# Cross attention's query projection folded into the keys of a decoder-layer kernel

## The chip, the cores and the metric

The program runs on the 8 cores of one Trainium2 chip. Cores 0 to 3 lie on one die, cores 4 to 7 on the other. Each core computes one block of 128 output rows: a batch has 4 blocks of 128 tokens, there are 2 batches, and all that a block needs of its batch is computed by its own core, with no exchange between cores. The metric is the device time of the slowest core, in microseconds (us).

## The reference, cut to what matters

The layer is three residual stages, each followed by a layer norm. First comes a selective scan (a Mamba mixer), then cross attention over 77 context tokens with 16 heads of 8 channels, then a block with routed self attention and routed experts. The middle stage is the one that changes:

```
x1 = layernorm(x + mixer(x))                  # 512 tokens x 128 channels
q  = (x1  @ Wq) split in 16 heads of 8
k  = (ctx @ Wk) split in 16 heads of 8        # 77 context tokens
v  = (ctx @ Wv) split in 16 heads of 8
scores = q k^T / sqrt(8) - mask - causal      # per head: 512 x 77
x2 = layernorm(x1 + softmax(scores) v)
```

All data are 4-byte floats, apart from a few selectors and masks in bf16.

## The kernel before

Everything is one launch with a program written by hand for each engine: `pe` (TensorE), `dve` (VectorE), `act` (ScalarE), `pool` (GpSimd), `sp` (the loads). An engine goes through its own list in order, and waits on named semaphores (`s[...]`) for the others. The order of the lists is all the scheduling there is.

**The scans.** The 512 tokens are two halves (`hf` 0 and 1) of 256. Each half has 8 units, so there are 16 units `u`, each with 128 x 1024 elements. For each unit TensorE spreads B and C over the partitions (`spread_b`, L489; `spread_c`, L500), ScalarE computes the decays (`decays`, four instructions, L1305), copies the spread C out of PSUM (`c_take`, L1324) and copies the scan's last column (`carry_out`, L1317), VectorE multiplies the input (`scan_input`, L934) and scans (`scan`, L960), GpSimd multiplies states by C (`products`, L1489), and TensorE sums these products into PSUM with the identity as weights (`add_states`, L512, two matmuls of 512 columns). A 4-byte matmul shows as two instructions in the trace. In its list TensorE is three units ahead with `spread_b` and two with `spread_c`. `scan(u)` waits, among others, for the decays of `u`, for the products of `u - 2`, and for `carry_out(u - 2)`, which in ScalarE's list stands right behind `c_take(u)`.

**Cross attention's keys.** `k_diag` is a 128 x 1232 tile in SBUF, with `(head, token)` along its columns: column `(h, t)` holds the 8 channels of head `h` of key `t` and zeros in the other 120 rows. GpSimd writes it once, behind the products of unit 1 (L1472). One product of a 128-channel query with it gives the scores of all 16 heads.

**Cross attention's queries.** When a half of the mixer is done, VectorE normalises it to `x1` (`x1_norm`, L998), TensorE transposes it (`x1_transposes`, L550), ScalarE copies that to `x1T` (`x1T_take`, L1328), TensorE multiplies by `wq` (`x_query`, L555), ScalarE copies the result, scaled, to `qT` (`query_take`, L1332), and `x_scores(i)` (L604, with the mask added by L605) computes the scores of one block of 128 tokens in three chunks of 512, 512 and 208 columns. Blocks 0 and 1 are of half 0, blocks 2 and 3 of half 1. `x_scores(0)` stands behind the last unit's spreads and writes banks 0 to 2, so it also waits for `dbu_done` of all 16 units (banks 0 and 1) and for `crep_ready` of all 16 (bank 2). On ScalarE `x1T_take(0)` stands between the decays and the `c_take` of unit 15, and `query_take(0)` behind it.

**Softmax.** VectorE adds the causal mask and takes the maximum (`x_max`, L1064 and L1065), subtracts it (`x_subtract`, L1072), ScalarE takes the exponential (`x_exp`, L1359), TensorE transposes (`x_transposes`, L615), ScalarE copies (`x_take`, L1370), TensorE multiplies by the values (`x_values`, L632). The rest of the mixer's second half (`add_states` of units 13 to 15, `gated(1)` L970, `project_out(1)` L543, `x1_norm(1)`) is interleaved with blocks 0 and 1; `x_scores(2)` cannot start before `x1` of half 1 is there.

Some places in TensorE's list have a few matmuls without use (`fill`, L391) for the time in which it waits.

Of the kernel before, what the change touches and what calls it, by code (L numbers as in the profile page):

```python
# [20 lines left out]
ACT = mybir.ActivationFunctionType  # L21
AX_X = mybir.AxisListType.X

P = 128
# [78 lines left out]
def decoder_layer(nc, a, out):  # L103
    with ExitStack() as ctx:
        def sb(name, shape, dt=F32):
            return ctx.enter_context(nc.sbuf_tensor(name, shape, dt))
# [93 lines left out]
        qT = sb("qT", [P, HALVES, TH])  # L200
# [98 lines left out]
        DELTA = 3  # L299

        def out_bank(hf):
            return (3, 6)[hf]
# [7 lines left out]
        def spread_bank(g):  # L310
# [15 lines left out]
            "wout_psum", "dve_chain", "var_ready", "rstd_ready", "resid_ready", "x1_ready", "x1T_psum", "x1T_ready", "q_psum", "qT_ready",  # L326
# [53 lines left out]
        def _(pe):  # L380
# [172 lines left out]
            def x_query(hf):  # L553
                pe.wait_ge(s["x1T_ready"], hf + 1)
                pe.matmul(ps[:, out_bank(hf), 0:TH], wq[:], x1T[:, hf, :], start=True, stop=True).then_inc(s["q_psum"], 1)  # L555
# [13 lines left out]
            for u in range(UNITS):  # L569
                if u == PAIRS + 5:  # L570
                    x1_transposes(0)
                if u + 3 < UNITS:
                    spread_b(u + 3)
                if u + 2 < UNITS:
                    spread_c(u + 2)
                if u == PAIRS + 3:
                    spread_values()
                if u in (1, 2):
                    skip_term(0, u - 1)
                if u in (PAIRS + 3, PAIRS + 4):  # L580
                    skip_term(1, u - PAIRS - 3)
                if u == PAIRS + 2:
                    project_out(0)
                if u == PAIRS + 5:
                    x_query(0)
                if u < UNITS - 3:
                    add_states(u)


            def x_scores(i):  # L590
# [9 lines left out]
                pe.wait_ge(s["qT_ready"], hf + 1)  # L600
                for c in range(0, FLAT, 512):
                    w = min(512, FLAT - c)
                    at = x_bank(i) + c // 512
                    pe.matmul(ps[:, at, 0:w], qT[:, hf, P * k:P * k + P], k_diag[:, c:c + w], start=True, stop=False)  # L604
# [32 lines left out]
            def n_transposes(hf):  # L637

                pe.wait_ge(s["qT_ready"], HALVES)
# [39 lines left out]
            x_query(1)  # L679
# [573 lines left out]
        def _(act):  # L1253
# [76 lines left out]
            def query_take(hf):  # L1330
                act.wait_ge(s["q_psum"], hf + 1)
                act.activation(qT[:, hf, :], ps[:, out_bank(hf), 0:TH], ACT.Copy, scale=SCALE_X).then_inc(s["qT_ready"], 1)  # L1332
# [21 lines left out]
            query_take(0)  # L1354
# [42 lines left out]
            query_take(1)  # L1397
# [224 lines left out]
```

## Time and profile before

| | |
|---|---|
| time, median of 3 runs | 191.5 us (191.28 to 192.41) |
| the profiled execution's own time | 190.76 us |
| its span, slowest core (core 4) | 189.0 us |
| spans of the other cores | 184.4 to 187.5 us |
| TensorE matmul busy, of the slowest core's span | 157.4 us (83%) |
| VectorE busy | 124.6 us (66%) |
| ScalarE busy | 68.0 us (36%) |
| GpSimd busy | 69.8 us (37%) |

The span runs from a core's first instruction to its last; the time has some 1.8 us more. A page of the profile lists busy time by engine, the chain of work that ended last (each piece is what released the next), and groups of instructions by source line. The timeline gives each instruction's start and duration. Loads end before the scans start and play no part in what follows. The granted clock is TensorE's: 1.00 is 2.4 GHz, 0.50 is 1.2 GHz, and a value between is a stretch that had both.

### The profile page before, as it was taken

Reading aid. Unit: us, or ns where it says so; the run is one execution under the profiler, and the core shown is the slowest. Engines: PE = TensorE matmul, PEld = TensorE weight load, DVE = VectorE, ACT = ScalarE, POOL = GpSimd, SP = SyncE. Lnnn points to the kernel's source line nnn. Section 1 sums busy time; section 2 is a strip of 40 time slices with the busy share of each in tenths; the row PEclk is TensorE's granted clock in tenths of the full one; section 3 lists DMA queues with packets and bytes.
Section 4 is the critical chain, followed back from the end, with each engine's and each line's share of the span. In section 5 each row is a group of like instructions: output and inputs, shape, how many; then the busy total and the mean of one; then the engine's idle time right before and its main releaser. Section 6 shows DMA issues by size and latency. Waiting matters only on the chain.

```text
span 189.0 us, 2272 instructions; the slowest of 8 cores (184.4 to 189.0 us)
## 1 busy us (share of the span) xinstructions
PE 157.4 (83%) x788; PEld 102.7 (54%) x788; DVE 124.6 (66%) x228; ACT 68.0 (36%) x150; POOL 69.8 (37%) x65
## 2 busy tenths in 40 slices
PE   6999893858966876893899979899999999989950
PEld 5888581323422324650345857585648878936640
DVE  0373799999899999999979534925626536024363
ACT  2032878570758575513202530362020022141210
POOL 3049007998675554466530010321066200000231
PEclk9999998795899699969579999996755899999996
DMA  3999840000000000000000000000000000000000
GB/s 69 281 225 263 224 129 0 0 2 2 0 3 0 0 0 0 0 2 0 3 0 0 0 0 0 2 3 0 0 0 0 3 0 0 0 3 0 0 0 16
DMA packets 9517, 5.82 MB, mean 31 GB/s; under 512 B 840, under 2 KB 9173, under 8 KB 9506
## 3 DMA queue, kind: packets, MB, share of 16 engines
q1 hardware_dynamic: 9506, 5.68, 11.9%
q8 instruction: 6, 0.10, 0.2%
q14 instruction: 5, 0.04, 0.1%
HBM read 5.60 MB, written 0.07 MB: 30 GB/s over the span
## 4 chain that ended last, share of the span: by engine, by line
PE 52%; DVE 22%; POOL 8%; ACT 7%; issue 7%; DMA 2%; DVEq 0%; POOLq 0%; SPq 0%; ACTq 0%
DVE states L960 9%; PE ps L512 6%; PE ps L713 5%; DVE ps L934 5%; PE ps L604 5%; PE ps L720 4%; PE ps L410 4%; PE ps L632 4%; POOL prod L1489 3%; PE ps L391 3%; ACT decay L1305 3%; PE ps L403 2%; PE ps L615 2%; DMA const<-in_consts 2%; PE ps L704 2%
## 5 line engine op out<-in xcount | busy, mean ns | idle before, releaser
L512 PE MATMUL ps<-prod,const 128*128 128x512 f32 x60 | 35.1, 719 | 5.4 <-POOL prod L1489 5.3
L1489 POOL TENSOR_TENSOR prod<-states,c_rep 128x1024 f32<-128x1024 f32 x10 | 23.5, 2352 | 18.3 <-ACT c_rep L1324 10.5
L1500 POOL TENSOR_TENSOR rstd<-var_eps,minus_half 128x2 f32<-128x2 f32 (+1 forms) x6 | 3.9, 654 | 67.4 <-DVE var_eps L992 67.4
L960 DVE TENSOR_TENSOR_SCAN states<-decay,ps 128x1024 f32<-128x1024 f32 x11 | 25.1, 2286 | 1.2 <-DVE ps L942 1.0
L512 PEld LDWEIGHTS ps<-prod,const 128*128 128x128 f32 x60 | 12.6, 228 | 18.1 <-issue 10.5
L934 DVE TENSOR_TENSOR ps<-du,ps 128x1024 f32<-128x1024 f32 x16 | 19.6, 1227 | 1.0
L1305 ACT ACTIVATE decay<-delta,neg_a 128x255 f32<-128x255 f32 x44 | 18.6, 496 | 1.0 <-DVE delta L890 1.0
L391 PE MATMUL ps<-pick_bf,ident_bf 128*128 128x512 bf16 x51 | 15.9, 433 | 0.0
L1489 POOL TENSOR_TENSOR prod<-states,xT 128x1024 f32<-128x1024 f32 x5 | 11.8, 2351 | 6.9 <-DVE states L960 6.9
L489 PE MATMUL ps<-bc_parts,sel 96*128 96x256 bf16 x32 | 6.6, 289 | 9.2 <-DVE ps L934 9.2
L489 PEld LDWEIGHTS ps<-bc_parts,sel 96*128 96x128 bf16 x32 | 2.6, 101 | 20.4 <-issue 20.2
L604 PE MATMUL ps<-k_diag,qT 128*128 128x512 f32 (+1 forms) x24 | 12.3, 599 | 1.1 <-ACT qT L1332 1.1
L960 DVE TENSOR_TENSOR_SCAN states<-early,ps 128x1024 f32<-128x1024 f32 x5 | 11.4, 2287 | 1.3 <-ACT carry L1317 0.7
L1359 ACT ACTIVATE xp<-xp 128x1232 f32<-128x1232 f32 x4 | 4.9, 1230 | 19.0 <-DVE xp L1072 19.0
L713 PE MATMUL ps<-prod,w_k 128*128 128x256 f32 x32 | 10.5, 457 | 0.0
L1324 ACT ACTIVATE c_rep<-ps 128x512 f32<-128x512 f32 x11 | 6.5, 593 | 10.6 <-PE ps L500 10.5
L632 PEld LDWEIGHTS ps<-v_diag,soft 128*128 128x128 f32 (+1 forms) x80 | 9.3, 193 | 1.5 <-ACT soft L1372 1.5
L632 PE MATMUL ps<-v_diag,soft 128*128 128x27 f32 (+1 forms) x80 | 9.6, 272 | 0.5 <-ACT soft L1372 0.4
L720 PEld LDWEIGHTS ps<-w_v,prod 128*128 128x128 f32 x64 | 9.3, 210 | 0.6
L720 PE MATMUL ps<-w_v,prod 128*128 128x128 f32 x64 | 9.3, 293 | 0.0
L1179 DVE TENSOR_TENSOR prod<-nT,ps 128x512 f32<-128x512 f32 x8 | 5.4, 684 | 5.3 <-PE ps L704 5.3
L1305 ACT ACTIVATE early<-delta,neg_a 128x255 f32<-128x255 f32 x20 | 8.5, 497 | 0.0
(228 smaller groups left out, 282.8 us busy)
## 6 DMA issues: line engine op xcount, KB each, us to landing
w<-in_L_ffn_w SPq DMA_DIRECT2D x2, 512.0 KB, 8.5
early<-in_L_attn_conv_k SPq DMA_DIRECT2D x1, 512.0 KB, 5.0
w_k<-in_L_ffn_k_proj SPq DMA_DIRECT2D x1, 512.0 KB, 7.6
w_v<-in_L_ffn_v_proj SPq DMA_DIRECT2D x1, 512.0 KB, 9.4
w_q<-in_L_ffn_q_proj SPq DMA_DIRECT2D x1, 512.0 KB, 10.0
w_o<-in_L_ffn_o_proj SPq DMA_DIRECT2D x1, 512.0 KB, 8.8
xp<-in_consts SPq DMA_DIRECT2D x1, 385.0 KB
const<-in_consts SPq DMA_DIRECT2D x1, 258.0 KB, 6.8
```

The costliest lines, as they stand in the source:

```text
L391: pe.matmul(bank(at), ident_bf[:], pick_bf[:].rearrange("p k t -> p (k t)"), start=True, stop=True)
L410: mm = pe.matmul(ps[:, conv_bank(hf, g), 0:TH], conv_k[:, t, P * g:P * g + P], xsT[:, g, TH * hf + t:TH * hf + t + TH], start=(t == 0), st ...
L489: mm = pe.matmul(ps[:, u % 2, TH * i:TH * (i + 1)], sel32[:, 2 * m + i, :], bc_parts[:, hf, :], start=True, stop=True)
L512: mm = pe.matmul(bank(y_bank(hf)), ident, products_of[u][:, HV * i:HV * (i + 1), :], start=(m == 0 and i == 0), stop=(m == PAIRS - 1 and i ...
L604: pe.matmul(ps[:, at, 0:w], qT[:, hf, P * k:P * k + P], k_diag[:, c:c + w], start=True, stop=False)
L632: mm = pe.matmul(ps[:, XAV, HD1 * h0:HD1 * (h0 + HC)], xpT[i % 2][0:rows, j, :], v_diag[0:rows, j, :], start=(j == 0), stop=True, skip_gro ...
L713: mk = pe.matmul(ps[:, K_BANKS[hf], 0:TH], w_k[:, e, :], xe[:, g % 4, i, :], start=(e == 0), stop=(e == E - 1), skip_group_check=True)
L720: mv_ = pe.matmul(ps[:, V_BANKS[hf], P * k:P * (k + 1)], xe[:, g % 4, i, P * k:P * k + P], w_v[:, e, :], start=(e == 0 and k == 0), stop=( ...
L934: dve.tensor_tensor(d_bu.rearrange("p (n h) t -> p n h t", n=2), du[:, hf].unsqueeze(1).to_broadcast([P, 2, HV, TH]), halves_of(u % 2).uns ...
L960: dve.tensor_tensor_scan(states[:, u % 2].rearrange("p q t -> p (q t)"), decay[u % 3].rearrange("p q t -> p (q t)"), d_bu.rearrange("p q t ...
L1305: act.activation(decay[u % 3][:, q, 1:], delta[:, hf, h, 1:], ACT.Exp, scale=neg_a[:, h, n:n + 1]).then_inc(s["decay_ready"], 1)
L1489: pool.tensor_tensor(products_of[u].rearrange("p (n h) t -> p n h t", n=2), states[:, u % 2].rearrange("p (n h) t -> p n h t", n=2), c_rep ...
```

## The change

`scores = (x1 Wq) Kdiag = x1 (Wq Kdiag)`. Instead of projecting each half of `x1` by `Wq`, the kernel multiplies `Wq` and `k_diag` once, early in the scans, writes the scaled result back over `k_diag` in place, and takes the scores from `x1T` directly.

- The new `key_scores(c)` on TensorE, c = 0, 1, 2, multiplies one chunk of 512, 512 and 208 columns. It stands in units 3, 4 and 5, behind `spread_c(u + 2)` and ahead of `add_states(u)`. It uses bank 7, so chunk c waits until chunk c - 1 has been copied.
- The new `key_take(c)` on ScalarE copies the chunk over `k_diag`, scaled. It stands at the end of units 5, 6 and 7.
- `x_query` and `query_take` are gone for both halves, and the tile `qT` with them. `x_scores` waits for `x1T_ready` and for the three chunks instead.
- `Wq` is handed over transposed, since it is now the stationary side of a product with `k_diag`.

```diff
+        WQK = 7
...
-            def x_query(hf):
-                pe.wait_ge(s["x1T_ready"], hf + 1)
-                pe.matmul(ps[:, out_bank(hf), 0:TH], wq[:], x1T[:, hf, :], start=True, stop=True).then_inc(s["q_psum"], 1)
+            def key_scores(c):
+
+                if c:
+                    pe.wait_ge(s["wqk_ready"], c)
+                else:
+                    pe.wait_ge(s["kdiag_ready"], 1)
+                    pe.wait_ge(s["e_ready"], HV * HALVES)
+                w = min(512, FLAT - 512 * c)
+                pe.matmul(ps[:, WQK, 0:w], wq[:], k_diag[:, 512 * c:512 * c + w], start=True, stop=True).then_inc(s["wqk_psum"], 1)
...
                 if u in (1, 2):
                     skip_term(0, u - 1)
+                if u in (3, 4, 5):
+                    key_scores(u - 3)
...
-                if u == PAIRS + 5:
-                    x_query(0)
                 if u < UNITS - 3:
                     add_states(u)
...
-                pe.wait_ge(s["qT_ready"], hf + 1)
+                pe.wait_ge(s["x1T_ready"], hf + 1)
+                pe.wait_ge(s["wqk_ready"], -(-FLAT // 512))
...
-                    pe.matmul(ps[:, at, 0:w], qT[:, hf, P * k:P * k + P], k_diag[:, c:c + w], start=True, stop=False)
+                    pe.matmul(ps[:, at, 0:w], x1T[:, hf, P * k:P * k + P], k_diag[:, c:c + w], start=True, stop=False)
...
             def n_transposes(hf):
-                pe.wait_ge(s["qT_ready"], HALVES)
+                pe.wait_ge(s["x1T_ready"], HALVES)
...
             x1_transposes(1)
-            x_query(1)
             x_scores(2)
...
-            def query_take(hf):
-                act.wait_ge(s["q_psum"], hf + 1)
-                act.activation(qT[:, hf, :], ps[:, out_bank(hf), 0:TH], ACT.Copy, scale=SCALE_X).then_inc(s["qT_ready"], 1)
+            def key_take(c):
+                w = min(512, FLAT - 512 * c)
+                act.wait_ge(s["wqk_psum"], c + 1)
+                act.activation(k_diag[:, 512 * c:512 * c + w], ps[:, WQK, 0:w], ACT.Copy, scale=SCALE_X).then_inc(s["wqk_ready"], 1)
...
                 if u == 3:
                     dt_log(1)
-            query_take(0)
+                if u in (5, 6, 7):
+                    key_take(u - 5)
...
             x1T_take(1)
-            query_take(1)
             x_exp(2)
...
-        value = np.ascontiguousarray(inputs[name])
+        value = np.ascontiguousarray(np.asarray(inputs[name]).T if name == "L0_xattn_Wq" else inputs[name])
```

## Rows read from the trace of the kernel before

**Rows 1.** The page: busy time by engine, and the chain that ended last.

```profile
PE 157.4 (83%) x788; PEld 102.7 (54%) x788; DVE 124.6 (66%) x228; ACT 68.0 (36%) x150; POOL 69.8 (37%) x65
...
PE 52%; DVE 22%; POOL 8%; ACT 7%; issue 7%; DMA 2%; DVEq 0%; POOLq 0%; SPq 0%; ACTq 0%
```

**Rows 2.** Spans and mean granted clock, the slowest core and another one.

```profile
core 0: 186.5 us, clock 0.914
...
core 4: 189.0 us, clock 0.883
```

**Rows 3.** The chain, 88 to 122 us, core 4: start, duration, what.

```profile
90.71 1.24 PE ps L555 x2
91.97 0.39 ACT qT L1332
92.36 0.14 issue
92.50 2.05 PE ps L604 x2
...
98.59 0.86 PE ps L604 x2
...
111.22 0.04 issue
111.26 0.71 PE ps L555 x2
...
112.53 1.10 PE ps L604 x2
```

**Rows 4.** Timeline, 84 to 128 us, core 4; in brackets idle time before and its releaser.

```profile
90.70 0.60 ACT L1324 ACTIVATE c_rep<-ps 128x512 f32<-128x512 f32 x1
...
96.12 0.25 DVE L1030 RECIPROCAL gates<-gate_s 128x16 f32<-128x16 f32 x1
...
97.53 1.44 DVE L1064 TENSOR_TENSOR late<-ps,const 128x1232 f32<-128x1232 f32 x1 [1.17 <-PE ps L605]
...
105.33 0.69 DVE L970 TENSOR_TENSOR gT<-zT,ps 128x512 f32<-128x512 f32 x1 [0.58 <-PE ps L512]
```

**Rows 5.** Timeline of VectorE on core 7, 95 to 97.8 us.

```profile
96.78 1.44 DVE L1064 TENSOR_TENSOR late<-ps,const 128x1232 f32<-128x1232 f32 x1
```

**Rows 6.** Timeline of TensorE on core 4, 46.5 to 57.6 us.

```profile
47.08 0.64 PE L500 MATMUL ps<-bc_parts,sel 96*128 96x256 bf16 x2
47.51 2.67 PE L512 MATMUL ps<-prod,const 128*128 128x512 f32 x4
...
50.24 0.38 PE L500 MATMUL ps<-bc_parts,sel 96*128 96x256 bf16 x2
```

**Rows 7.** The same stretch on ScalarE, core 4.

```profile
50.66 0.60 ACT L1324 ACTIVATE c_rep<-ps 128x512 f32<-128x512 f32 x1 [0.62 <-PE ps L500]
51.15 0.20 ACT L1317 ACTIVATE carry<-states 128x4 f32<-128x4 f32 x1
51.25 1.69 ACT L1305 ACTIVATE decay<-delta,neg_a 128x255 f32<-128x255 f32 x4
```

**Rows 8.** The same stretch on VectorE, core 4: the scans of units 5 and 6.

```profile
48.58 2.29 DVE L960 TENSOR_TENSOR_SCAN states<-early,ps 128x1024 f32<-128x1024 f32 x1 [0.67 <-ACT carry L1317]
...
52.23 2.29 DVE L960 TENSOR_TENSOR_SCAN states<-decay,ps 128x1024 f32<-128x1024 f32 x1
```

**Rows 9.** The same stretch on core 1: carry of unit 4, scan of unit 6.

```profile
49.95 0.20 ACT L1317 ACTIVATE carry<-states 128x4 f32<-128x4 f32 x1
...
52.36 2.29 DVE L960 TENSOR_TENSOR_SCAN states<-decay,ps 128x1024 f32<-128x1024 f32 x1
```

**Rows 10.** Stretches, core 4: width, busy by engine, then the granted clock.

```profile
48.00:54.00 6.00, 5.58 (x18) 2.32 (x17) 5.29 (x3) 5.01 (x14) 3.76 (x2) 0.91 0.01 3
...
96.00:98.00 2.00, 2.00 (x7) 1.01 (x6) 0.80 (x3) 0.00 (x0) 0.00 (x0) 0.78 0.00 0
...
136.00:148.00 12.00, 11.45 (x39) 7.38 (x38) 6.06 (x27) 1.57 (x4) 7.46 (x12) 0.50 0.00 0
```

**Rows 11.** The last of these stretches on core 0.

```profile
136.00:148.00 12.00, 10.14 (x52) 7.40 (x51) 7.87 (x33) 1.57 (x4) 7.44 (x12) 0.86 0.00 1
```

More of the change, by code:

```diff
@@ L199, in decoder_layer @@
         mask_parts = sb("mask_parts", [96, FLAT], BF16)
-        qT = sb("qT", [P, HALVES, TH])
         xp = sb("xp", [P, 2, FLAT])
@@ L325, in decoder_layer @@
             "dbu_done", "seeded", "first_ready", "carried_ready", "decay_ready", "scan_done", "carry_done", "crep_ready", "prod_done", "sum_done", "g_ready",
-            "wout_psum", "dve_chain", "var_ready", "rstd_ready", "resid_ready", "x1_ready", "x1T_psum", "x1T_ready", "q_psum", "qT_ready",
+            "wout_psum", "dve_chain", "var_ready", "rstd_ready", "resid_ready", "x1_ready", "x1T_psum", "x1T_ready", "wqk_psum", "wqk_ready",
             "ctxT_psum", "ctxT_ready", "kv_psum", "kv_ready", "vrep_psum", "kdiag_ready", "vdiag_ready", "vone_ready",
```

## The prediction

> **What bounds the kernel now.** I read the page first: the chain that ended last is 52% TensorE and 22% VectorE [rows 1]. An average is no answer here, so I followed the chain in order of time. In the scans it is VectorE's: one scan of 2.29 us and one multiplication per unit, with TensorE and ScalarE working ahead. From 89.8 us to the end of cross attention it is mostly TensorE's, with small copies of ScalarE between. Both projections stand in it, one for each half of x1 [rows 3]. Then I read the timeline around the two ends of the change: what else the first scores wait for [rows 4], whether VectorE would follow if TensorE came sooner [rows 4, 5], and how late TensorE's list is where the new products go in [rows 6 to 9]. Last come the granted clock and its differences between cores [rows 2, 10, 11].
>
> **Removed, first half of x1.** The projection starts at 90.71 and takes 1.24 us at 1.2 GHz, its copy takes 0.39, and the scores start at 92.50, with 0.14 us from the copy's end to that start [rows 3]. The gain isn't the whole 1.79 us from 90.71 to 92.50. The scores also write bank 2, and ScalarE copies the last C out of it from 90.70 to 91.30 [rows 4]. That copy becomes the last wait. With the same 0.14 us behind it (taken from the row, not reasoned), the scores start at 91.44: 1.06 us sooner.
>
> What of this reaches the end depends on the clock. In the two microseconds from 96.00 the granted clock is 0.78 [rows 10]. A share f at 0.5 and the rest at 1.00 gives 1 - 0.5 f = 0.78, so f = 0.44: TensorE is at 1.2 GHz up to about 96.88, and at 2.4 GHz behind it. It is busy without a gap from 92.50 on. I take the rise to come at the same time after the change, because TensorE is busy from 91.44 on instead, and the projection that fills 90.71 to 91.95 now goes. Then the 1.06 us are added at the low clock and are worth half as much at the high one: 0.53 us. If the rise comes sooner with the work, the gain is the full 1.06; if it comes later by the 1.24 us of the projection, 0.62 of it is lost again and the gain is -0.09. Both ends stay in the range.
>
> Beside this row I weigh the Trainium skill, "TensorE: Matmul & The Clock Gate", section "What's actually happening": the throttled clock is the default, and activity is what releases it. By that rule the projection, useless as work, was useful as activity, and taking it out could delay the rise. This speaks against the change; the trace shows a rise some 6 us behind the projection's start, and can't tell whether the projection had a part in it.
>
> Does VectorE follow? Before its first maximum it is idle for 1.17 us, its own list being done at 96.37 [rows 4]. So it can take the scores up to 1.16 us sooner there, and the 0.53 fits. From 97.53 to `gated(1)` at 105.33 it works 7.2 us and waits 0.58 us for TensorE [rows 4], so from there TensorE's time decides as well. On core 7 VectorE goes into its first maximum without idle time [rows 5]: that core can gain only the second wait, some 0.6 us. So 0.53 holds on both kinds of core.
>
> **Removed, second half of x1.** The projection starts at 111.26, directly on ScalarE's copy of x1T; its 0.71 us (2.4 GHz), the copy of qT and the hand-overs take until 112.53, when the scores of block 2 start [rows 3]. Nothing else is late there: bank 2 and bank 0 have been free since the copies of block 0's weights, and no new copy takes the wait. A projection starts 0.04 us behind its copy and scores start 0.14 us behind theirs [rows 3], so the start moves to 111.22 + 0.14 = 111.36, 1.17 us sooner. Everything from there to the norm is one chain (scores, values, maximum, subtraction, exponential), and none of it waits for a load, so the 1.17 us stay. A core that runs this stretch at 1.2 GHz gains 0.5 us more, since its projection is 1.24 us long.
>
> **Added, TensorE in the scans.** Three products of 4-byte data. A product of 512 columns is 0.86 us at 2.4 GHz [rows 3], so 1.72 at 1.2; one of 208 columns is 208/512 of that, 0.35 and 0.70. Together 2.07 us to 4.14 us. TensorE has that time in the scans; the question is who waits behind the first one. It goes in between `spread_c` of unit 5, which ends at 47.72, and the sums of unit 3 from 47.51 (the starts overlap) [rows 6]. Behind those sums are the spreads for unit 6 at 50.24. Behind them ScalarE copies C at 50.66, having waited 0.62 us for them, and behind this copy stands the carry of unit 4, at 51.15 for 0.20 us [rows 7], without which the scan of unit 6 can't start; it started at 52.23 [rows 8]. So the slack is 52.23 - 51.35 = 0.88 us, less a hand-over between engines, for which I take the 0.14 us of the chain [rows 3]: 0.74 us. The low clock of this stretch ends at about 48.00 + 6 x 0.18 = 49.1, from its 0.91 [rows 10]; the product takes over low-clock time that the sums now fill, and all behind is pushed by its high-clock length, 0.86 us. That is 0.12 us over the slack; with the weight loads of one more operand I take 0.15 us. Elsewhere there is more room: on core 1 the carry ends at 50.15 and the scan starts at 52.36, 2.2 us [rows 9], and there the product costs nothing. If the clock stays low throughout, the pushed length is 1.72 us for the product and 1.72 more for the sums behind it, less what they already spend low; see the second rival. The second and third products stand ahead of the sums of units 4 and 5, and TensorE catches up in the wait for unit 7's multiplication, which VectorE reaches only behind two instructions for the second half's step sizes.
>
> **Added, ScalarE.** `key_take(0)` waits for the first product, so the four decays of unit 6 are queued behind TensorE. The product ends at 49.3, the copy takes 0.60 us (as the copy of 128 x 512 does [rows 4, 7]), four decays take 1.69 [rows 7]: 51.6, and the scan of unit 6 waits until 52.3 in any case. That cover is 0.7 us. The other two copies (0.60, and at most 0.60 for 208 columns) fall behind the decays of unit 7 from 51.25 to 52.94 [rows 7] and ahead of the second half's step sizes, which ScalarE has to await in any case. Cost zero; with the cover gone it is what the clock adds, counted in the second rival. The extra waits on a finished semaphore (`wqk_ready` ahead of each block's scores) I bound between nothing and 0.1 us for both blocks on the chain; I take nothing, since the row shows 0.14 us with three waits ahead of the same instruction. The transposed `Wq` is a load of the same size.
>
> **The sum.** On the profiled core: -0.53 - 1.17 + 0.15 = -1.55. On a core with room in the scans: -1.70. I take -1.6 us. The profiled execution had 190.76 us (span 189.0), and would have 189.2; it lies 0.74 under the median of the runs shown, which is what will be compared. So 191.5 - 1.6 = **189.9 us**, 0.8% less. What this measurement can tell from no change is about 1%, 1.9 us: the forecast lies just inside it.
>
> **Rivals.**
> First, the clock rises with the work or a cold stretch goes. Full 1.06 us in the first half, 1.17 to 1.7 in the second, nothing lost in the scans: -2.2 to -2.8, **188.7 to 189.3 us**. For it: all the added TensorE work is where it has gaps, and the gap of the projection's copy goes. Against: TensorE was already busy all the way to the rise.
>
> Second, slower: the first key product meets the low clock, and the scan of unit 6 waits. Place: TensorE's list between `spread_c` of units 5 and 6. If TensorE stays at 1.2 GHz from 47.72, the product takes 1.72 us, the two sums 3.44, and the spreads about 0.8: 53.7 us. Then copy 0.5, carry 0.2, hand-over 0.14: the scan at 54.5 instead of 52.23, +2.3 us. Less 0.53 and 1.17: +0.6, **192.1 us**. It decides the sign from the point at which the spreads come 0.74 + 1.70 = 2.44 us late; in this execution they come 0.86 late. The late scan of unit 5 on core 4, released by the carry [rows 8], shows the mechanism exists; the other cores' room speaks against it, but the slowest core sets the time.
>
> Third, the first half's gain isn't there, because VectorE or the projection's part in the rise takes it, and the key products cost some tenths: -1.17 + 0.09 + 0.5 = -0.6, **190.9 us**. For it: VectorE had no idle time on core 7 [rows 5].
>
> Fourth, the rest of the kernel answers with another clock. Core 4 has 0.50 in the 12 us from 136 and core 0 has 0.86 there [rows 10, 11], and their spans differ by 2.5 us [rows 2]. The shift of everything ahead of it could move any core to the one or the other. It has no sign; it gives up to some 2 us either way on the slowest core, and alone could reach 193 us together with the second rival.
>
> That the change does nothing at all is only possible if scores wait for something else in both places; the rows exclude it for the second half.
>
> **How the numbers follow.** Forecast 0.62 (188.9 to 190.9); first rival 0.14; third 0.14; second 0.06; fourth on its own 0.04. The range takes the first rival's lower end and goes down to 188.4 for the clock, and up to 191.8, beyond the third: it leaves out the second and half of the fourth. Faster by over 1% (under 189.6) is the first rival and a good third of the forecast: 0.37. Slower by over 1% (over 193.4) needs the second and the fourth together: 0.05. Within 1%: 0.58.
>
> **What would show it.** In the trace after, the first scores should start right behind the last copy of C, by 0.1 to 0.2 us, and not behind x1T; the scores of block 2 start 0.15 us behind the second x1T; scans 5 to 6 lie 3.65 to 3.9 us apart on every core; TensorE's rise in the first scores stays at the same distance from the last multiplication of the scans. The forecast is wrong if scan 6 is late by over half a microsecond on most cores, if the first maximum moves by less than 0.3 us on cores that had idle time there, or if the stretch behind the scores of block 2 is longer than before.

## The result, and the profile after

| | before | after |
|---|---|---|
| time, median | 191.62 us (4 runs) | 188.88 us (4 runs) |
| ratio | | 0.984, 95% interval 0.980 to 0.989 |
| profiled execution, span of the slowest core | 190.76, 189.0 us (core 4) | 188.89, 187.1 us (core 1) |
| mean span of the eight cores, profiled execution | 186.7 us | 184.4 us |

The ratio is 3.0 us of 191.6. The forecast was 1.6 us, with a range that holds the measured time. The sign was right; the size was a little over half.

Ratios, and the medians given for e7 to e12, leave out executions in which cores of a die ran at a lower clock throughout; these come with any kernel of this program, and the table of spans below uses only dies without it.

The page of the kernel after, busy time by engine and the chain that ended last (rows 1 are its counterpart):

```profile
PE 153.8 (82%) x790; PEld 101.0 (54%) x790; DVE 124.8 (67%) x228; ACT 68.6 (37%) x151; POOL 69.6 (37%) x65
...
PE 49%; DVE 33%; issue 7%; ACT 5%; DMA 2%; POOL 1%; DVEq 0%; POOLq 0%; SPq 0%
```

TensorE has 3.6 us less to do on its slowest core, although it has two matmul instructions more: the slowest core now has less low-clock time (mean clock 0.914 against 0.883). The chain at the two places of the change, core 1 (start, duration, what), against [rows 3]:

```profile
89.45 0.45 PE ps L550 x2
...
90.20 0.60 ACT c_rep L1330
90.81 0.35 issue
91.16 2.04 PE ps L611 x2
93.20 0.43 PE ps L612
93.63 1.71 PE ps L611 x2
...
99.48 5.17 PE ps L512 x12
...
110.20 0.39 ACT x1T L1334
110.59 0.29 issue
110.88 2.05 PE ps L611 x2
```

Both projections are gone. The first scores (L611) start behind the last copy of C, as forecast, but 0.36 us behind it and not 0.14; the scores of block 2 start 0.29 us behind x1T.

The granted clock in the first scores, core 0. It falls close to the start of the last scan in both kernels (0.24 us ahead of it before, 0.15 us after), so the two can be laid side by side. First the last scan and the first scores, then two stretches: width, busy by engine, the clock. Kernel before:

```profile
89.92 2.29 DVE L960 TENSOR_TENSOR_SCAN states<-decay,ps 128x1024 f32<-128x1024 f32 x1 [0.20 <-DVE ps L942]
90.84 2.05 PE L604 MATMUL ps<-k_diag,qT 128*128 128x512 f32 x2 [0.56 <-ACT qT L1332]
...
89.70:92.70 3.00, 2.44 (x5) 0.68 (x4) 2.80 (x4) 0.46 (x2) 0.90 (x2) 0.50 0.02 5
93.30:96.30 3.00, 3.00 (x8) 1.49 (x7) 1.70 (x3) 0.00 (x0) 1.33 (x1) 0.50 0.00 0
```

Kernel after, the same core:

```profile
91.26 2.29 DVE L966 TENSOR_TENSOR_SCAN states<-decay,ps 128x1024 f32<-128x1024 f32 x1 [0.20 <-DVE ps L948]
91.48 2.05 PE L611 MATMUL ps<-k_diag,x1T 128*128 128x512 f32 x2 [1.05 <-ACT c_rep L1330]
...
91.15:94.15 3.00, 2.67 (x4) 1.33 (x5) 2.89 (x3) 0.00 (x0) 0.90 (x2) 0.50 0.02 5
94.60:97.60 3.00, 3.00 (x11) 1.41 (x10) 2.97 (x4) 0.00 (x0) 1.37 (x1) 1.00 0.00 0
```

Before, the clock stays at 1.2 GHz for 6.8 us; after, it is back at 2.4 GHz behind 3.4 us. In the first three of them TensorE was busy for 2.44 us and is for 2.67 now. This is what the forecast had left out of its likeliest case.

One execution has eight cores, and they differ, so the comparison is made over them: for each core the start of the last scan, of `gated(1)`, of the router's first logits (L653 of before), of the attention scores (L784 of before), and the time for which the granted clock was low between the first two. Means of eight cores, us:

| kernel | last scan to gating | of it low clock | gating to logits | logits to attention | cores with a long low stretch |
|---|---|---|---|---|---|
| before | 13.92 | 5.39 | 21.73 | 36.47 | 7 of 8 |
| after | 13.00 | 4.34 | 20.14 | 36.37 | 4 of 8 |
| e1, e9: after again | 12.43, 12.91 | 2.53, 3.87 | 20.33, 20.51 | 36.36, 36.53 | 0, 3 |
| e2: second half only | 13.97 | 5.41 | 20.33 | 35.99 | 6 |
| e3: first half only | 13.02 | 4.29 | 21.36 | 36.20 | 5 |
| e4: keys unused | 13.76 | 4.91 | 22.84 | 36.63 | 5 |
| e5: before, gap filled | 12.85 | 3.25 | 22.20 | 36.36 | 1 |
| e6: after, scores delayed | 14.73 | 6.72 | 21.10 | 36.51 | 8 |
| e7: after, gap filled | 12.43 | 2.94 | 20.11 | 36.47 | 1 |
| e8: scores before the copy | 12.76 | 4.33 | 20.33 | 36.22 | 5 |
| e10: router later | 13.01 | 4.23 | 20.14 | 36.87 | 6 |
| e11: e8 and filled | 12.28 | 3.34 | 19.92 | 36.42 | 1 |
| e12: all | 12.10 | 3.06 | 19.92 | 35.67 | 1 |

A low stretch around the first scores is some 3.4 us long, or some 6.8 us (10.2 on four cores); "long" stands for the second and third. On some cores there is none. The scans take 63.3 to 63.7 us in all of these, and from the attention scores to the end of the span it is 23.6 us. In e4 the mean of gating to logits holds core 1 with 26.8 us, of which 13.7 at the low clock.

The number of long stretches is not the kernel's alone. Where the low stretch begins, against the last scan, differs from core to core in each kernel, and most of these beginnings lie ahead of anything that the edits below change. So cores have to be compared that begin alike. Old first half: before, e2, e4; new first half: after, e1, e3, e9.

| low stretch begins, us behind the start of the last scan | old: cores, low stretch, last scan to gating | new: the same | difference of pairs that begin within 0.2 us of each other (e10 taken in with the new) |
|---|---|---|---|
| -2.9 to -2.6 | 2, 10.2 us, 15.11 | 3, 6.8 us, 13.01 | 2.1 us |
| -2.6 to -0.3 | 11, 6.8 us, 14.03 | 9, 6.8 us, 13.66 | 0.4 to 0.5 us |
| -0.25 to 0.2 | 5, 6.8 us, 14.41 | 12, 3.4 us, 12.47 | 1.9 to 2.0 us |
| 0.2 to 0.6 | 5, 3.4 us, 12.90 | 5, 3.4 us, 12.60 | 0.2 to 0.3 us |
| no low stretch | 1, 12.10 | 3, 12.10 | 0.0 us |

The first half's gain up to the gating is thus some 2 us on 7 cores of 24 and 0.5 us or less on the others, 0.85 us in the mean.

Mean spans of the cores, with the error of the mean over dies:

| kernel | mean span, us | kernel before, same chip |
|---|---|---|
| after (e1; e9) | 184.22 +- 0.20; 184.10 +- 0.20 | 187.13 +- 0.15; 187.48 +- 0.23 |
| e2 second half only | 185.97 +- 0.30 | 187.13 |
| e3 first half only | 185.44 +- 0.26 | 187.13 |
| e4 keys unused | 187.14 +- 0.18 | 187.13 |
| e5 before, filled | 186.44 +- 0.22 | 187.28 +- 0.15 |
| e6 after, delayed | 186.31 +- 0.59 | 187.28 |
| e7 after, filled | 184.09 +- 0.22 | 187.28 |
| e8 scores before the copy | 183.35 +- 0.36 | 187.28 |
| e10 router later | 184.08 +- 0.15 | 187.48 |
| e11 e8 and filled | 183.19 +- 0.22 | 187.48 |
| e12 all | 183.09 +- 0.27 | 187.48 |

### The profile page after: what moved, and what is told of

Its sections match the earlier page's. It is cut to its first block, busy times and chain, and to the rows that moved or that the text cites. A ratio compares the mean times of both kernels' runs of the same rounds, so it can differ in the third digit from the quotient of the medians.

```text
span 187.1 us, 2281 instructions; the slowest of 8 cores (182.9 to 187.1 us)
## 1 busy us (share of the span) xinstructions
PE 153.8 (82%) x790; PEld 101.0 (54%) x790; DVE 124.8 (67%) x228; ACT 68.6 (37%) x151; POOL 69.6 (37%) x65
## 4 chain that ended last, share of the span: by engine, by line
PE 49%; DVE 33%; issue 7%; ACT 5%; DMA 2%; POOL 1%; DVEq 0%; POOLq 0%; SPq 0%
DVE states L966 15%; DVE ps L940 9%; PE ps L611 6%; PE ps L719 5%; PE ps L512 4%; PE ps L726 4%; PE ps L410 4%; PE ps L639 4%; PE ps L391 3%; PE ps L403 3%; PE ps L622 2%; DMA const<-in_consts 2%; PE ps L710 2%; DVE xp L1078 1%; PE ps L612 1%
## 5 line engine op out<-in xcount | busy, mean ns | idle before, releaser
L512 PE MATMUL ps<-prod,const 128*128 128x512 f32 x60 | 31.8, 659 | 5.5 <-POOL prod L1496 5.5
L512 PEld LDWEIGHTS ps<-prod,const 128*128 128x128 f32 x60 | 11.6, 208 | 17.7 <-issue 10.0
L611 PE MATMUL ps<-k_diag,x1T 128*128 128x512 f32 (+1 forms) x24 | 14.4, 690 | 1.8 <-ACT c_rep L1330 1.0
L391 PE MATMUL ps<-pick_bf,ident_bf 128*128 128x512 bf16 x51 | 15.7, 427 | 0.0
L489 PE MATMUL ps<-bc_parts,sel 96*128 96x256 bf16 x32 | 6.1, 271 | 10.8 <-DVE ps L940 10.8
L1330 ACT ACTIVATE c_rep<-ps 128x512 f32<-128x512 f32 x11 | 6.5, 593 | 10.2 <-PE ps L500 10.1
L719 PE MATMUL ps<-prod,w_k 128*128 128x256 f32 x32 | 9.8, 432 | 0.0
L611 PEld LDWEIGHTS ps<-k_diag,x1T 128*128 128x128 f32 x24 | 5.8, 259 | 6.6 <-issue 6.2
```

The source lines that it names most:

```text
L391: pe.matmul(bank(at), ident_bf[:], pick_bf[:].rearrange("p k t -> p (k t)"), start=True, stop=True)
L489: mm = pe.matmul(ps[:, u % 2, TH * i:TH * (i + 1)], sel32[:, 2 * m + i, :], bc_parts[:, hf, :], start=True, stop=True)
L512: mm = pe.matmul(bank(y_bank(hf)), ident, products_of[u][:, HV * i:HV * (i + 1), :], start=(m == 0 and i == 0), stop=(m == PAIRS - 1 and i ...
L611: pe.matmul(ps[:, at, 0:w], x1T[:, hf, P * k:P * k + P], k_diag[:, c:c + w], start=True, stop=False)
L719: mk = pe.matmul(ps[:, K_BANKS[hf], 0:TH], w_k[:, e, :], xe[:, g % 4, i, :], start=(e == 0), stop=(e == E - 1), skip_group_check=True)
```

## The experiments

### The change in parts: e1 to e4

The changed kernel again (e1), as the reference of the three that follow.

> The changed kernel itself, on the chip of the three below. The first comparison had a ratio of 0.984, about 3 us, where the forecast was 1.6 us. Theory A (the two removed waits are worth what the traces show, 0.9 us and 1.2 us over the eight cores, and the rest is a clock that happened to be kinder): 0.985 to 0.991, and the mean of the eight cores' spans 2.0 to 2.6 us under before. Theory B (the extra microsecond belongs to the change): 0.980 to 0.986 again.

Measured: ratio 0.984 (0.972 to 0.995), cores' mean 2.9 us under before. So the 3 us are the change's, not luck of the first comparison.

The second half only (e2). The mirror (e3) exchanges the halves. In both, the half that keeps the projection multiplies by the transposed `Wq`, so its scores are not the reference's, with the same amount of work.

```diff
+        wk_diag = sb("wk_diag", [P, FLAT])
...
-                pe.wait_ge(s["x1T_ready"], hf + 1)
-                pe.wait_ge(s["wqk_ready"], -(-FLAT // 512))
+                if hf == 0:
+                    pe.wait_ge(s["qT_ready"], 1)
+                else:
+                    pe.wait_ge(s["x1T_ready"], hf + 1)
+                    pe.wait_ge(s["wqk_ready"], -(-FLAT // 512))
...
-                    pe.matmul(ps[:, at, 0:w], x1T[:, hf, P * k:P * k + P], k_diag[:, c:c + w], start=True, stop=False)
+                    pe.matmul(ps[:, at, 0:w], (qT if hf == 0 else x1T)[:, hf, P * k:P * k + P], (k_diag if hf == 0 else wk_diag)[:, c:c + w], start=True, stop=False)
```

> The key products are made and copied into a tile of their own; blocks 2 and 3 take their scores from x1T and that tile, blocks 0 and 1 still go through the projection and qT (with Wq transposed, so that their scores are not the reference's). Theory A: the second wait alone, 1.2 us of 191.6: ratio 0.992 to 0.995. Theory B (most of the extra comes from the first half, where the projection goes): below 0.995 only by the 1.2 us, and the first half then must show over 1.5 us. The gap between the second x1T and the scores of block 2 should be 0.3 us instead of 1.3, and the first scores start as before, 1.2 us behind the last copy of C.

> The mirror of the last: blocks 0 and 1 directly from x1T, blocks 2 and 3 through the projection and qT (with Wq transposed). Forecast's term: 0.53 us. Theory A by the traces of before and after (start of the scores to the second half's gating, mean of eight cores): 0.9 us, ratio 0.994 to 0.997. Theory B: 1.5 us or more, under 0.992. A sum of this and the last that falls short of the whole change would mean that the two gains aren't independent.

Measured: e2 is 1.16 us under before (185.97 against 187.13), e3 is 1.69 us under it. The sum is 2.85 and the whole change 2.91 us, so nothing speaks against two independent halves. The errors are 0.3 us each: that the first half is the larger one is not shown, but its 1.69 us are clear of the 0.53 that were forecast. Chain for chain, the second half gives what was forecast, 1.17 us. Timeline of e2, core 1: no projection between x1T and the scores.

```profile
109.99 0.39 ACT L1345 ACTIVATE x1T<-ps 128x256 f32<-128x256 f32 x1 [1.13 <-PE ps L552]
...
110.63 1.10 PE L622 MATMUL ps<-wk_diag,x1T 128*128 128x512 f32 x2 [0.68 <-ACT x1T L1345]
```

The added work alone (e4): the kernel before, with `key_scores` and `key_take` where the change has them, and `wk_diag` as their output.

```diff
+                if u in (3, 4, 5):
+                    key_scores(u - 3)
...
+                if u in (5, 6, 7):
+                    key_take(u - 5)
```

> The kernel before, with the three key products and their copies added where the change has them, into a tile that nobody reads. It prices the added work alone. Forecast: 0 on most cores, 0.15 us where the clock is low at unit 5; ratio 0.999 to 1.003. Rival (the added work keeps the clock up and is itself a gain): below 0.998. Second rival (the scan of unit 6 waits): over 1.004, with the distance of scans 5 and 6 over 3.8 us on several cores.

Measured: ratio 1.002 (0.999 to 1.005), mean span 187.14 against 187.13. The added products and copies cost nothing that can be measured, and they don't raise the clock of the first scores either (4.91 us low, against 5.39 and 5.41 in the other two kernels with the old first half). On core 5 the forecast's delay is there. VectorE, scans of units 5 and 6:

```profile
47.97 2.29 DVE L974 TENSOR_TENSOR_SCAN states<-early,ps 128x1024 f32<-128x1024 f32 x1 [0.67 <-ACT carry L1331]
...
51.76 2.29 DVE L974 TENSOR_TENSOR_SCAN states<-decay,ps 128x1024 f32<-128x1024 f32 x1 [0.17 <-ACT carry L1331]
```

They lie 3.79 us apart instead of 3.65 [rows 8], and the scan of unit 6 now waits for the carry: 0.14 us, with 0.12 to 0.15 forecast. The kernel after, core 2, shows what made the carry late:

```profile
47.05 0.63 PE L500 MATMUL ps<-bc_parts,sel 96*128 96x256 bf16 x2
47.48 1.81 PE L561 MATMUL ps<-k_diag,x_wq 128*128 128x512 f32 x2
...
49.13 1.88 PE L512 MATMUL ps<-prod,const 128*128 128x512 f32 x4
49.33 0.60 ACT L1339 ACTIVATE k_diag<-ps 128x512 f32<-128x512 f32 x1 [0.91 <-PE ps L561]
49.82 1.69 ACT L1311 ACTIVATE decay<-delta,neg_a 128x255 f32<-128x255 f32 x4
...
51.07 0.38 PE L500 MATMUL ps<-bc_parts,sel 96*128 96x256 bf16 x2
...
51.48 0.60 ACT L1330 ACTIVATE c_rep<-ps 128x512 f32<-128x512 f32 x1
51.98 0.20 ACT L1323 ACTIVATE carry<-states 128x4 f32<-128x4 f32 x1
...
52.31 2.29 DVE L966 TENSOR_TENSOR_SCAN states<-decay,ps 128x1024 f32<-128x1024 f32 x1
```

The key product (L561) takes 1.81 us, partly at the low clock. Two paths then end together. TensorE's spreads for C end at 51.45, counted from the scan of unit 5 some 0.9 us later than in the kernel before [rows 6, 8]: this is the path of the forecast. ScalarE waits for the product (0.91), copies (L1339), and its decays of unit 6 end at 51.51, just where the copy of C and the carry follow. The forecast had this second path covered by 0.7 us for the scan; for the carry behind it there was less. The trace can't tell which of the two would have been enough by itself. The price is 0.1 us, on few cores.

### What the first half gives: e5 to e8

Two explanations were left for the extra microsecond of the first half. Either the clock answers to how busy TensorE is just ahead of the scores (C), or it is only where the start of the scores falls (D). That the low stretches merely began elsewhere in the first comparison is a third, and the table by beginnings is there to take it out. e5 touches the kernel before by one matmul without use, into a bank that is free by then (the entry `query0` of the table FILL goes from 0 to 1), and by the wait that makes sure of it:

```diff
+            pe.wait_ge(s["dbu_done"], UNITS)
-            fill("query0", SPARE)
+            fill("query0", 0)
```

> The kernel before with one matmul without use (512 columns, bf16, into bank 0) in TensorE's gap of 0.56 us between the first projection and the first scores. Measured so far, from the last scan to the second half's gating: the granted clock is low for 6.8 us on most cores of the kernels with the old first half (24 cores, mean of the overlap 5.2 us) and for 3.4 us on most of those with the new one (3.7 us). Theory C (an unbroken TensorE lets the clock rise sooner): with the gap filled the low stretch falls to 3.4 us on most cores, the overlap to about 3.7 us, and the kernel gains 0.7 us. Rival D (it is only where the start of the scores falls): unchanged, 5.2 us, ratio 0.998 to 1.002.

Measured: ratio 0.995 (0.989 to 1.000), mean span 0.84 us less, with an error of 0.27; low clock 3.25 us, one core of 8 with a long stretch. The last scan to gating went from 13.92 to 12.85. But the two profiled executions also differ in what the fill can't touch: before has five cores whose low stretch begins 0.8 us or more ahead of the last scan, ahead of the projection, and e5 has one. So I compare cores that begin alike. On core 4 of e4, which has the old first half, the low stretch begins 0.15 us behind the start of the last scan, and the first scores start 0.69 us behind it:

```profile
91.19 0.70 PE L567 MATMUL ps<-x1T,x_wq 128*128 128x256 f32 x2 [0.25 <-ACT x1T L1342]
92.46 2.04 PE L618 MATMUL ps<-k_diag,qT 128*128 128x512 f32 x2 [0.56 <-ACT qT L1351]
```

```profile
91.95:94.95 3.00, 2.49 (x4) 1.21 (x5) 3.00 (x3) 0.36 (x1) 0.90 (x2) 0.50 0.02 5
95.35:98.35 3.00, 3.00 (x7) 1.53 (x6) 1.88 (x4) 0.00 (x0) 1.13 (x1) 0.50 0.00 0
```

On core 7 of e5 both distances are the same, 0.15 and 0.69 us:

```profile
90.93 0.70 PE L555 MATMUL ps<-x1T,x_wq 128*128 128x256 f32 x2 [0.25 <-ACT x1T L1329]
91.47 0.43 PE L391 MATMUL ps<-pick_bf,ident_bf 128*128 128x512 bf16 x1
92.19 2.04 PE L604 MATMUL ps<-k_diag,qT 128*128 128x512 f32 x2 [0.30 <-ACT qT L1333]
```

```profile
91.70:94.70 3.00, 2.70 (x5) 1.23 (x5) 3.00 (x3) 0.35 (x1) 0.90 (x2) 0.50 0.03 5
95.10:98.10 3.00, 3.00 (x11) 1.44 (x10) 2.93 (x5) 0.00 (x0) 1.12 (x1) 1.00 0.00 0
```

The low stretch is 6.8 us long on the one and 3.4 us on the other, last scan to gating 14.46 and 12.78 us. With the fill all four cores that begin at -0.05 to 0.15 are short; without it all five at -0.24 to 0.16 are long. One matmul (L391) whose result nobody reads brings the rise forward, with the projection, its wait and the start of the scores where they were. That speaks for C and against D. It does so only there: on the three other cores of e5 with a low stretch (cores 1, 2 and 5) last scan to gating is that of cores without the fill that begin alike (12.85, 12.85 and 14.07 us, against 12.85 on core 7 of before and 14.07 on its core 4). So most of the fall from 7 long stretches to 1 is where they began.

e6 does the reverse: three small copies on ScalarE, for which the first scores of the changed kernel wait.

```diff
+                pe.wait_ge(s["pad_done"], 3)
...
+            for n in range(3):
+                if n:
+                    act.wait_ge(s["pad_done"], n)
+                act.activation(pad[:], x[:, 0].rearrange("p k c -> p (k c)"), ACT.Copy).then_inc(s["pad_done"], 1)
```

> The changed kernel, in which ScalarE makes three copies of 128 x 256 without use behind the last copy of C and the first scores wait for them: they start 1.15 us later, with TensorE idle instead of in the projection. Both theories expect the low clock back at 5.2 us or more of overlap. The forecast's arithmetic (the rise keeps its time, the delay is worth half) gives +0.55 us against the changed kernel. Theory C and D both give more: 1.1 us and up to 1.7 more where the low stretch doubles, so +1.5 to +2 us.

Measured: all 8 cores have the long low stretch, 6.72 us; last scan to gating 14.73 us, 1.95 us more than in the changed kernel (12.78, mean of after, e1 and e9), for scores that start 1.0 us later (1.34 against 0.38 us behind the last copy of C). Mean span 186.3 +- 0.6. Core 1, whose low stretch begins 0.12 us behind the start of the last scan:

```profile
93.29 2.04 PE L613 MATMUL ps<-k_diag,x1T 128*128 128x512 f32 x2 [2.03 <-ACT pad L1368]
```

```profile
92.50:95.50 3.00, 2.21 (x3) 0.99 (x4) 3.00 (x3) 0.61 (x2) 1.05 (x1) 0.50 0.02 5
96.00:99.00 3.00, 3.00 (x7) 1.53 (x6) 1.37 (x4) 0.00 (x0) 0.80 (x1) 0.50 0.00 0
```

From 96 TensorE is busy all the time at 1.2 GHz; this core takes 14.71 us to the gating, and core 2 of e3, which begins alike, 12.54. Compared by beginnings, the delay of 1.0 us costs 0.5 us on two cores (3 and 6), whose low stretch is no longer than without it, just as the forecast's arithmetic has it, and 2.2 to 2.3 us on the six others, whose low stretch is 3.4 us longer. The mean of twice its length is a mixture of the two.

e7 fills the gap that the changed kernel still has, with the same edit as e5.

> The changed kernel with one matmul without use (512 columns, bf16) in the gap of 1.0 us ahead of the first scores, from the last multiplication of the scans on. Theory C: the overlap with the low clock falls from 3.7 us to 3.4 us or less, no core has 6.8 us, and the kernel gains 0.1 to 0.3 us. Rival D: no change, with up to 0.1 us lost where the matmul ends behind the release of the scores.

Measured: ratio to before 0.976 (0.967 to 0.984), low clock 2.94 us, one core with a long stretch against 7 of 24 in after, e1 and e9. Its mean span, 184.09, is that of the changed kernel within the errors. By beginnings only core 6 shows a large effect: its low stretch begins 1.25 us ahead of the last scan and is short, 12.10 us to the gating, where core 3 of after has 13.65. The others gain 0.0 to 0.2 us. The slowest core, which the time is made of, seems to gain (median 186.6 us against 188.9 and 189.1), but the intervals overlap, and I don't call that shown.

e8 exchanges two pairs in the changed kernel: `spread_c` of unit 15 ahead of `x1_transposes(0)` on TensorE, `c_take` ahead of `x1T_take` on ScalarE.

```diff
-                if u == PAIRS + 5:
-                    x1_transposes(0)
                 if u + 3 < UNITS:
                     spread_b(u + 3)
                 if u + 2 < UNITS:
                     spread_c(u + 2)
+                if u == PAIRS + 5:
+                    x1_transposes(0)
...
+                c_take(u)
                 if u == UNITS - 1:
                     x1T_take(0)
-                c_take(u)
```

> The changed kernel with two pairs exchanged: spread_c of unit 15 ahead of the transposes of x1, and the copy of the last C ahead of x1T's. What the first scores wait for last is then x1T or the last multiplication, not the copy of C: the start should follow the last multiplication's end by 0.3 us instead of 0.65. Arithmetic of the forecast: 0.35 us sooner, worth 0.2 us. Rival: VectorE's own list (done 4.6 us behind the release of the scores on most cores now) is already the bound there, and nothing is gained: 0.0 us.

Measured: the start moves as expected. Last scan to gating is 12.76 us, in the mean no better than the changed kernel's, and five of eight cores have the long low stretch. But these five begin 0.98 to 2.56 us ahead of the last scan, where the changed kernel is long as well. Against cores of the kernels with the new first half that begin alike each core gains 0.2 to 0.4 us, with 0.2 forecast. The mean span is 0.8 us under e1's and e9's, from seven dies, with 0.4 us of error.

### Versions: e9 to e12

> The changed kernel once more, as the reference on this chip for the three below. Mean span of cores on undisturbed dies so far 184.2 and 184.8 us: 184.0 to 185.0 again, some 2.5 to 3 us under the kernel before.

Measured: 0.987 (0.982 to 0.992), mean span 184.10.

e10 moves `router_columns()` on VectorE from behind the last scan to behind `x_finish(0)`.

> The changed kernel with VectorE's small router operations (L1033 to L1036, one of 2.24 us) moved from between the last scan and the first maximum to its idle time ahead of the third maximum. In the changed kernel VectorE goes from them into the first maximum with 0.17 us between on most cores, so they may be what bounds the first half now. If so: first maximum up to 1.5 us sooner, gating 0.3 to 1.0 us sooner on cores whose clock is high, mean span 0.3 us less. If TensorE is the bound there all the same: gating unchanged, 0.0 us.

Measured: 0.986 (0.980 to 0.992), mean span 184.08: nothing. All eight cores of the profiled execution have a low stretch. VectorE of e10, core 3:

```profile
94.59 1.44 DVE L1069 TENSOR_TENSOR late<-ps,const 128x1232 f32<-128x1232 f32 x1 [2.06 <-PE ps L612]
...
102.39 0.69 DVE L976 TENSOR_TENSOR gT<-zT,ps 128x512 f32<-128x512 f32 x1 [0.58 <-PE ps L512]
```

Without the router operations VectorE is idle for 2.06 us, and the 0.58 us in front of the gating are those of [rows 4]. TensorE's sums set the gating on such cores, and the 0.17 us between L1036 and L1070 on core 5 of the kernel after only looked like a bound:

```profile
94.83 0.25 DVE L1036 RECIPROCAL gates<-gate_s 128x16 f32<-128x16 f32 x1
95.00 1.38 DVE L1070 TENSOR_TENSOR late<-ps,const 128x1232 f32<-128x1232 f32 x1
```

On a core without a low stretch it is one. There last scan to gating is 12.10 us in the kernels of e1, e4, e5, e7 and e9 alike, and VectorE goes through it without a wait. Core 7 of e7, from its last scan (89.46) to the gating:

```profile
94.50 1.38 DVE L1071 TENSOR_TENSOR late<-ps,const 128x1232 f32<-128x1232 f32 x1
...
101.56 0.68 DVE L977 TENSOR_TENSOR gT<-zT,ps 128x512 f32<-128x512 f32 x1
```

The one such core with the router operations moved is core 1 of e12 (last scan at 93.09). It takes 10.57 us, and waits for TensorE again:

```profile
95.86 1.44 DVE L1070 TENSOR_TENSOR late<-ps,const 128x1232 f32<-128x1232 f32 x1 [0.19 <-PE ps L612]
...
103.66 0.69 DVE L977 TENSOR_TENSOR gT<-zT,ps 128x512 f32<-128x512 f32 x1 [0.58 <-PE ps L512]
```

e11 is e8 with one matmul without use behind the wait for x1T (bank 3); e12 is e11 with e10's move.

> The exchange of the last copy of C and x1T's (0.35 us sooner, mean span 183.4 with a wide spread) together with one matmul without use between x1T and the first scores. Theory C: what spoilt the exchange on three cores (6.8 us of low clock again) was TensorE's longer gap, so with the gap filled the overlap is 3.4 us or less on most cores, and the mean span 183.0 to 183.6. Rival D: as without the fill, overlap 4.3 us.

> The last with the router operations moved as well: the best version by what the runs point to. If the three are independent: mean span 182.5 to 183.4, ratio to the kernel before 0.970 to 0.980. If VectorE isn't the bound: equal to the kernel without the move.

Measured: e11 0.975 (0.969 to 0.981), e12 0.977 (0.969 to 0.985). One core of 8 has the long low stretch in both, and low clock is 3.34 and 3.06 us where e8 had 4.33. By beginnings the fill shows on one core of e11: core 7 begins 1.00 us ahead of the last scan and takes 12.10 us, where core 3 of e8 begins 0.98 us ahead and takes 13.51. On the others it is 0.1 us or less to either side, and the rest of the difference is where the low stretches began. Mean spans are 183.19 and 183.09, 0.9 and 1.0 us under the changed kernel beside them (e9), with an error of 0.3; medians 186.9 and 186.8 us against 189.1 (e9) and 191.5 (before). Both beat the change as it was made; which of the two is better, and whether either is better than e8 (183.35 +- 0.36), is not told apart.

## Why the prediction was right in sign and short in size

**Second half: right.** 1.17 us forecast, 1.17 us between the ends of x1T and the starts of the scores (mean 1.45 before, 0.28 after), 1.16 us in the spans of e2. Two errors cancel in it: the hand-over is 0.13 us longer than assumed, and two of the cores of before ran the projection at the low clock, which was priced but not put in the sum. Where the clock stays high from gating to logits, that stretch goes from 20.98 to 19.91 us, 1.07 us.

**First half, start: mis-sized.** I took the 0.14 us of the chain for any hand-over to the scores. It is 0.14 where the last wait in the list is the last to be met [rows 3], 0.25 to 0.31 behind x1T, with one wait left behind it (`wqk_ready`), and 0.36 to 0.41 behind the copy of C, with two left. So the start moved by 0.77 us (1.15 to 0.38, means of eight cores), not 1.06. The bound of "nothing to 0.1 us for both blocks" was wrong: the finished waits behind the one that is met last cost 0.1 to 0.3 us in each of the two places. The row that I used has its three waits ahead of the last one, which says nothing on waits behind it. On e6 the copies without use are awaited last in the list, and the hand-over is 0.14 us again, with the same operands as in the changed kernel. It is not a fixed sum for each wait of the list: with two left, block 2 of e6 takes only 0.21 to 0.26 us, and with three left (`dbu_done` met last) e8 takes 0.32 to 0.36. In the trace one wait instruction can hold two waits, and such instructions start 0.11 to 0.16 us apart.

**First half, clock: the step that failed.** "I take the rise to come at the same time after the change." On 7 of the 23 cores with the old first half and a low stretch it came 3.4 us sooner on the core of the changed first half that begins alike, and the gain up to the gating was 1.9 to 2.1 us. On the 16 others the rise kept its time, and the gain was 0.2 to 0.5 us: the forecast's arithmetic, with half of the 0.77 us in place of half of 1.06. In the mean that is 0.85 us. Without regard to beginnings it looks like more. The three kernels with the old first half have the long low stretch on 18 of 24 cores and 5.24 us of low clock; the four with the new one on 12 of 32 and 3.76 us; last scan to gating 13.88 us against 12.84. A part of this is that the low stretch began 0.3 us or more ahead of the last scan on 13 of 24 cores there and on 12 of 32 here.

The first rival, at 0.14, had the earlier rise, and the measured time lies in its range. That is in part luck: it took the full 1.06 us on each core, and no pair of cores shows that; what there is are small gains and large ones. I had set "TensorE was already busy all the way to the rise" against it, from the 3.5 us ahead of the rise; what mattered was the three microseconds ahead of those, in which TensorE was idle for 0.56 us behind the projection. e5 and e6 show that filling idle time there brings the rise forward by 3.4 us on some cores, and lengthening it puts it back by as much, and that on others neither moves it. How busy TensorE is does not decide it by itself: on core 5 of e5 it is busy for 2.81 us of the three behind 89.40, more than on core 7, and the low stretch is long all the same:

```profile
89.40:92.40 3.00, 2.81 (x8) 1.31 (x7) 2.77 (x3) 1.37 (x3) 1.50 (x1) 0.50 0.00 0
93.00:96.00 3.00, 3.00 (x6) 0.99 (x5) 2.71 (x4) 0.00 (x0) 2.34 (x1) 0.50 0.03 5
```

What else enters stays open.

The rule of the Trainium skill that I had weighed ("TensorE: Matmul & The Clock Gate", "What's actually happening": activity releases the throttle) agrees with the four cores of e5 that turned short. I drew only half of it: the projection is activity, and so are the scores that take its place, while the 0.56 us of waiting for its copy were not.

**Where the rest of the 1.7 us lies.** 0.85 us of the first half's gain lies up to the gating; the whole is 1.69 us in e3, with an error of 0.3. The rest lies behind the gating, on the same cores. Of the kernels with the old first half seven cores had the longer low stretch in the table by beginnings, and on just these seven (cores 0 and 6 of before, 2 and 3 of e2, 0, 3 and 4 of e4) and on core 1 of e4 the clock falls again before the logits. On the five of them in before and e4 gating to logits takes 24.0 us, where the others but core 1 of e4 take 21.0; before, core 0, is low from 110 to 117. In e3 only core 6 does so. Two us up to the gating and three behind it on 7 cores of 24, and 0.4 on the others, make some 1.7 us: an estimate from these rows. e5 took 22.2 us there because its four short cores fall again for 3.4 us (22.7 us) and not for 6.8. Why the clock falls there, and why it doesn't in e3, stays open.

**Scans: right in size.** 0.15 us on a core with a low clock, 0 on others; e4 gives 0.0 +- 0.2 us. The second rival, 2.3 us late, did not occur on any core: with the key products scans 5 and 6 lie at most 3.85 us apart in the profiled executions of after and e1 to e4. The delay on the hit cores went through ScalarE's decays as much as through TensorE's list, and the forecast had priced only the second.

**VectorE: right where the clock is low.** It followed, and was not the bound (e10). On cores without a low stretch it was, at 12.10 us before and after, and there the first half gave nothing up to the gating; that was the third rival's case, on 4 of 56 cores of before, after, e1 to e4 and e9. The fourth was a worry without sign, and logits to attention is 36.0 to 36.9 us in every kernel, save 35.7 in e12.

## What to carry to other kernels

When a small matmul with a copy behind it is taken off the chain, price not only its two durations but the granted clock of what follows: look at where TensorE is idle at the low clock, ahead of the rise, and ask which idle time goes. Where an engine must wait just ahead of a long stretch of matmuls at the low clock, a single matmul without use in the gap is a cheap test of it, and can be a gain in itself. Before a change is credited with fewer or shorter low stretches, compare cores whose low stretch begins at the same place: a mean over eight cores mixes gains of 0.4 and of 2 us, and one execution can hold more of the one kind by chance. Waits that are long met belong ahead of the wait that is met last.

## What the runs showed of the hardware

- One matmul of 0.4 us in a gap of 0.56 us made the low stretch behind it 3.4 us long instead of 6.8 on the four cores of e5 on which the clock fell within 0.15 us of the start of the last scan: 1.7 us up to the gating. On its other cores it did nothing there. In the mean span e5 gained 0.84 us, with an error of 0.27.
- Idle time of 1.0 us ahead of the scores cost 0.5 us up to the gating where the rise kept its time, and 2.2 to 2.3 us where it came 3.4 us later (e6, two and six cores).
- A wait that is met last costs TensorE 0.14 us to the start of the scores with no finished wait behind it, 0.25 to 0.31 us with one, 0.21 to 0.41 with two and 0.32 to 0.36 with three (before, after, e6, e8).
